# Four-part transformer chain on eight cores: the loads and products of the first two iterations reordered, shifted queries copied by VectorE there

## The chip, the cores and the metric

The kernel runs on the 8 cores of one Trainium2 chip. Each core gets 4 of the 32 sequences (256 tokens of 256 features) and all the weights, and no core talks to another. The metric is the device time of the slowest core in microseconds (us).

## The reference, cut to what matters

```python
x = L0(x)   # (x - mean) * rsqrt(var + eps) * weight + bias + tanh(cond @ lin_w.T + lin_b), then * weight + bias
# L1, with gamma, beta and alpha each cond @ w.T
x = x + a_alpha * attention(gamma * rmsnorm(x) + beta)          # 16 heads of 16, softmax over 256 keys
x = x + f_alpha * (silu(h @ gate_w.T) * (h @ hidden_w.T) @ out_w.T + out_b)      # h: 256, hidden: 1024
# L2: an adapter whose weights depend on the condition
Wd_b = Wd + 0.1 * (cond @ Wdd.T + bdd).reshape(B, 128, 256)     # and Wu_b likewise
x = x + relu(x @ Wd_b.T + bd) @ Wu_b.T + bu
# L3
h = x * ((cond @ norm_w.T + 1) * rsqrt(mean(x * x) + eps))
val, gate = split(h @ up_w.T)                                   # 2 x 1024
x = act_quant(val * gelu(gate)) @ weight_quant(down_w).T + x    # 8-bit activations, three-valued weights
```

`weight_quant` divides by the mean of `abs(down_w)`, rounds, and cuts to -1, 0, 1.

## The kernel before

**Precision.** Most products are made in three passes of a rounded high part and a remainder: `wqkv`, `wo`, `wgh` (gate and hidden), `wout` and `wup` are loaded as float32, ScalarE casts the high part (`..._hi`), and VectorE or GpSimd subtracts it to get the low part (`..._lo`). The loaded matrix lies in the memory of its own low part.

**Iterations.** The program is a software pipeline. `every` runs `iteration(i, ...)` for i from -1 to 5, on each engine its own code, tied by semaphores. In iteration i the attention of sequence i runs in slots 3 to 11 (`pairs`), interleaved with the gate and hidden tiles of sequence i-1 (`ffn`); behind the slots come the front of sequence i+1 (`front`: norm, turned features `xt`, q/k/v products), the adapter and the last layer of sequence i-1, and the output of i-2 (`tail`). In iterations -1 and 0 no feed-forward work exists yet, so these two hold little else than attention, the front and the preparation of weights. Iteration 0's slots work the first attention.

**A slot of attention.** TensorE makes `scores` of one head pair in the bank S (L473), and turns keys and queries of the next pair into TB (`pair_in`, L461), which ScalarE copies out (`pair_out`, L1011). VectorE takes the row maximum (`maximum`, L1369) and writes its negative into a row of `q_st` (L1372). TensorE turns these shifted queries again (`pair_shift`, L488), ScalarE copies them (`shifted_q`, L1016), TensorE makes `key_scores` in ST (L504), ScalarE takes the exponential (`probs`, L1105), and `values` (L518) multiplies by v. A turn into TB waits for the copies of what lay there.

**The adapter's weights.** `hyper_fill(n)`, n from 0 to 15 (L568), multiplies the condition by a 1 MB piece (`hload`, three buffers) of the big matrix; VectorE copies the result to `hout` (`hyper_copy`, L1358), two at a time are stored to DRAM, and later the adapter reads them back as `hyp`. The buffers lie where `wup_hi` and `wup_lo` will be: the loads of `wup` start when all 16 fills are stored. A load into a used buffer waits for the fill three before it (`hyper_done`). Where each fill runs is told by `FILL_AT` (iteration and slot) and by direct calls: 0 to 4 in iteration -1, 5 to 8 in iteration 0's slots, 9 to 12 behind them, 13 to 15 in iteration 1's slots.

**Queues.** All large loads are issued by SyncE in the order of its code (`setup_loads`, `setup_rest`), and a wait in it holds all that follows. `rows` (4 rows of the condition, among them the residual factors) is made by `row_products` (TB) and `setup_gates`, and stored to DRAM before SyncE goes on (`row_steps` 5). `cols` come from `column_products` and `setup_columns`. The three-valued weight is made by VectorE in four passes over `wdn` (128x2048) and one small product, `down_mean`, `down_sum`, `down_quantise`, `down_cut`, `down_trits`, all in iteration -1. GpSimd makes the low parts of `wo`, `wgh` (four pieces of 128x1024) and `wup` (eight of 128x512), and small steps on which others wait: the inverse roots of the norms (`rms`, L1759) and `hl` (L1782), the low part of the hidden tiles.

Of the kernel before, what the change touches and what calls it, by code (L numbers as in the profile page):

```python
# [62 lines left out]
def main_block(nc, ctx, d, t):  # L63
# [101 lines left out]
    half = sb("half", [P, T])  # L165
    warm = sb("warm", [P, 1])
# [7 lines left out]
    def bank(name, n):  # L174
# [25 lines left out]
        first_full c0_first w_loaded table_warm lin_loaded first_steps  # L200
# [10 lines left out]
    FILL_AT = {(0, 5): 5, (0, 7): 6, (0, 9): 7, (0, 11): 8, (1, 5): 13, (1, 6): 14, (1, 7): 15}  # L211
    FILLS_BEFORE_FFN = 13
# [15 lines left out]
    UP_AT = {10: (0, 1), 11: (2, 3)}  # L228
# [72 lines left out]
    def _(sp):  # L301
# [75 lines left out]
        def iteration(i, front, pairs, ffn, tail):  # L377
# [31 lines left out]
            if tail:  # L409
                sp.wait_ge(s["out_ready"], at(c, 2, 2))  # L410
                sp.dma_start(rows_of(d["out"][c]), out_t[:, :, :]).then_inc(s["out_stored"], 16)

        every(iteration)
        sp.wait_ge(s["out_stored"], 16 * SEQS)

    @block.tensor
    def _(pe):
# [90 lines left out]
        def values(i, g):  # L508
# [23 lines left out]
        def column_products():  # L532
# [21 lines left out]
        def hyper_fill(n):  # L554
# [17 lines left out]
        def hidden_tile(b, pairs, tail, f, halves=(0, 1)):  # L572
# [1349 lines left out]
```

## Time and profile before

| | |
|---|---|
| median of 3 runs | 320.31 us (319.92 to 323.83) |
| profiled execution, its own time | 318.77 us |
| its span on the slowest core (core 4) | 317.0 us (other cores 311.3 to 316.9) |
| TensorE busy | 271.2 us, 86% |
| VectorE busy | 192.6 us, 61% |
| ScalarE busy | 173.0 us, 55% |
| GpSimd busy | 89.7 us, 28% |
| bytes moved by DMA | 32.03 MB, nearly all in the first 127 us |

The page divides the span in 40 slices of 7.9 us; TensorE shows full slices from slice 17 on, and gaps only before it, so the stretch to read closely is the first 130 us. Times in the rows below count from the start of the span. "Idle" in square brackets is how long the engine stood before the instruction, and behind the arrow is what released it.

### The profile page before, as it was taken

What the parts mean: (1) busy time and instruction counts of PE and PEld (TensorE: products, weight loads), DVE (VectorE), ACT (ScalarE), POOL (GpSimd) and SP (SyncE); (2) the same over time, 40 slices, a digit from 0 to 9 for tenths busy, and PEclk for the clock granted to TensorE, in tenths of its full rate; (3) what the DMA queues carried; (4) which work ended last, traced back from release to release, by engine and by line L of the source; (5) the groups of instructions that cost most, each with busy time, mean ns of one, the idle gap of its engine ahead of it and who ended that gap; (6) DMA issues with size and microseconds to landing.
All of it is one profiled execution on the core that took longest, in us unless ns stands there. A gap on an engine that the chain in (4) does not pass through costs nothing.

```text
span 317.0 us, 5404 instructions; the slowest of 8 cores (311.3 to 317.0 us)
## 1 busy us (share of the span) xinstructions
PE 271.2 (86%) x2048; PEld 208.9 (66%) x2048; DVE 192.6 (61%) x402; ACT 173.0 (55%) x357; POOL 89.7 (28%) x102
## 2 busy tenths in 40 slices
PE   1498289939888995899998999999999979999994
PEld 0444145416566685788786889877778957899872
DVE  1779546705776835454899726468974235883475
ACT  2334236765576584856586665667756334644422
POOL 4101000475202194953012551120303115044200
PEclk9999857987999997999999999999999999999999
DMA  6987899873997276021000001100000020000000
GB/s 138 333 281 210 239 333 310 273 269 86 177 319 239 62 87 248 0 88 48 1 2 0 35 2 30 41 16 0 3 33 2 2 64 2 2 1 0 2 33 33
DMA packets 10245, 32.03 MB, mean 101 GB/s; under 512 B 1250, under 2 KB 4899, under 8 KB 7660
## 3 DMA queue, kind: packets, MB, share of 16 engines
q1 hardware_dynamic: 9990, 31.62, 33.6%
q8 instruction: 16, 0.26, 0.3%
q10 hardware_dynamic: 230, 0.08, 0.1%
q14 instruction: 9, 0.07, 0.1%
HBM read 29.58 MB, written 2.11 MB: 100 GB/s over the span
## 4 chain that ended last, share of the span: by engine, by line
PE 62%; DVE 12%; DMA 11%; ACT 5%; POOL 4%; issue 3%; SPq 1%; ACTq 0%; DVEq 0%; POOLq 0%
PE M L435 16%; PE TB L424 4%; DMA hload<-in_hyper 4%; PE ST L435 4%; DMA wup_in<-in_wup 4%; PE M L568 3%; PE OB L435 3%; PE S L473 3%; PE OB L518 3%; PE S L424 3%; PE ST L504 3%; PE TB L461 3%; PE OB L424 2%; DVE mx L1369 2%; DMA cond_dup<-in_cond_dup 2%
## 5 line engine op out<-in xcount | busy, mean ns | idle before, releaser
L1782 POOL TENSOR_TENSOR hl<-hf,hh 128x256 fp32r<-128x256 f32 x32 | 24.5, 768 | 80.1 <-ACT hh L1028 79.9
L1369 DVE TENSOR_REDUCE mx<-S 128x4 f32<-128x1024 f32 x32 | 39.0, 1218 | 5.7 <-PE S L473 5.6
L1105 ACT ACTIVATE probs<-ST 128x1024 f32<-128x1024 f32 x32 | 32.9, 1028 | 0.9 <-PE ST L504 0.4
L435 PE MATMUL M<-bh,wgh_hi 128*128 128x256 f32 x96 | 27.2, 306 | 0.0
L568 PE MATMUL M<-hload,cond 128*32 128x512 f32 x128 | 19.8, 694 | 8.3 <-DMA hload<-in_hyper 7.0
L435 PE MATMUL M<-bh,wgh_lo 128*128 128x256 f32 x96 | 24.7, 279 | 0.0
L1016 ACT CAST kq_t<-TB 128x256 fp32r<-128x256 f32 x32 | 11.9, 370 | 22.5 <-PE TB L488 22.3
L1547 DVE SCALAR_TENSOR_TENSOR gp<-th,M 128x256 f32<-128x256 f32 x24 | 10.1, 419 | 21.3 <-ACT th L1091 21.3
L1011 ACT CAST kq_t<-TB 128x512 fp32r<-128x512 f32 x32 | 18.8, 587 | 6.7 <-PE TB L461 6.5
L1759 POOL TENSOR_TENSOR r<-v,half 128x2 f32<-128x2 f32 x15 | 10.5, 700 | 40.0 <-DVE v L1581 39.2
L424 PE MATMUL TB<-wout_hi,hh 128*128 128x256 f32 x56 | 17.4, 311 | 4.4 <-issue 3.2
L435 PEld LDWEIGHTS M<-bh,wgh_hi 128*128 128x128 f32 x96 | 18.0, 187 | 4.6 <-issue 2.1
L435 PE MATMUL M<-bl,wgh_hi 128*128 128x256 f32 x96 | 19.1, 280 | 0.0
L1358 DVE COPY hout<-M 128x512 f32<-128x512 f32 x16 | 11.0, 688 | 13.1 <-PE M L568 13.0
L473 PE MATMUL S<-kq_t 64*128 64x256 f32 x128 | 16.1, 330 | 3.3 <-DVE mx L1369 2.4
L435 PEld LDWEIGHTS M<-bh,wgh_lo 128*128 128x128 f32 x96 | 18.1, 188 | 0.0
L518 PE MATMUL OB<-probs,v_ext 128*32 128x256 f32 x256 | 17.1, 385 | 1.1 <-ACT probs L1105 1.1
L1091 ACT ACTIVATE th<-M 128x256 f32<-128x256 f32 x24 | 9.2, 385 | 15.9 <-PE M L435 15.9
L1028 ACT CAST hh<-hf 128x256 fp32r<-128x256 f32 x32 | 13.0, 406 | 7.1 <-DVE hf L1553 7.0
L504 PE MATMUL ST<-kq_t 64*128 64x256 f32 x128 | 16.7, 340 | 0.2 <-ACT probs L1105 0.2
L473 PEld LDWEIGHTS S<-kq_t 64*128 64x128 f32 x128 | 10.4, 197 | 9.5 <-issue 4.9
L424 PE MATMUL TB<-wout_hi,hl 128*128 128x256 f32 x56 | 16.4, 292 | 0.0
(279 smaller groups left out, 763.6 us busy)
## 6 DMA issues: line engine op xcount, KB each, us to landing
hload<-in_hyper SPq DMA_DIRECT2D x16, 1024.0 KB, 10.4
wgh_in<-in_wgh SPq DMA_DIRECT2D x2, 1024.0 KB, 17.2
wup_in<-in_wup SPq DMA_DIRECT2D x2, 1024.0 KB, 12.5
xin<-in_x SPq DMA_DIRECT2D x4, 256.0 KB, 5.5
wdn<-in_wdn SPq DMA_DIRECT2D x1, 1024.0 KB, 17.5
hyp_scratch<-hout SPq DMA_DIRECT2D x32, 32.0 KB
frow<-rows_scratch SPq DMA_DIRECT2D x4, 256.0 KB, 3.4
wout_in<-in_wout SPq DMA_DIRECT2D x1, 1024.0 KB, 12.7
```

The costliest lines, as they stand in the source:

```text
L424: mm = pe.matmul(out, left(x, k), right(y, k), start=(start and k == 0 and n == 0), stop=(stop and k == chunks - 1 and n == len(PASSES) - 1))
L435: mm = pe.matmul(out, left(x, k), right(y, k), start=(step == 0 and k == 0 and n == 0), stop=(step == 1 and k == chunks - 1 and n == len(p ...
L473: mm = pe.matmul(S[:, h, tt * L:(tt + 1) * L], q_t[own, p % KV_BUFS, tt * P:(tt + 1) * P], k_t[own, p % KV_BUFS, :], start=True, stop=True)
L504: mm = pe.matmul(ST[:, h, kb * L:(kb + 1) * L], k_t[own, p % KV_BUFS, kb * P:(kb + 1) * P], q_t[own, p % KV_BUFS, :], start=True, stop=True)
L518: mm = pe.matmul(OB[32 * j:32 * j + 32, 0, (g % 2) * L:(g % 2 + 1) * L], v_ext[:, kb, 4 * g + j, :], probs[:, (2 * g + j // 2) % P_BUFS, j ...
L568: mm = pe.matmul(fill_bank(n)[g * GROUP:(g + 1) * GROUP, :], cond2[:, :], hload[buf][:, g, :], start=True, stop=True)
L1011: nc.scalar.copy(kq_t[:, buf, :], TB[:, 0, :]).then_inc(s["kq_ready"], 1)
L1016: nc.scalar.copy(q_t[:, p % KV_BUFS, :], TB[:, 0, 0:L]).then_inc(s["qm_ready"], 1)
L1028: nc.scalar.copy(hh[:, f, :], hf[:, f % 2, :]).then_inc(s["hh_ready"], 1)
L1105: A(probs[:, p % P_BUFS, :, :, :].rearrange("p h k q -> p (h k q)"), ST[:, :, :].rearrange("p h n -> p (h n)"), ACT.Exp, scale=SCORE_SCALE ...
L1369: dve.tensor_reduce(mx[:, :, 2 * p:2 * p + 2], S[:, :, :].rearrange("p h (t n) -> p t h n", t=T), AX.X, ALU.max).then_inc(s["max_ready"], 1)
L1782: pool.tensor_tensor(hl[:, f, :], hf[:, f % 2, :], hh[:, f, :], ALU.subtract).then_inc(s["hl_ready"], 1)
```

## The change

Nothing that is computed changes, except that a rounding of one piece at the very end is done by ScalarE instead of VectorE. Moved are:

- **Loads.** The three first `hload` pieces go ahead of `wdn`, `wo` goes ahead of it too, the loads of pieces 3 and 4 are issued ahead of the wait for `rows`, and `wout` is loaded in iteration 0 instead of 1.
- **Iteration -1.** `column_products` is split (4 of its 10 products first, 6 behind the q/k products), `row_products` goes behind the v products, fill 2 behind that, and `pair_in(0)` now waits for the first step of `setup_gates` and for the identities. The weight `wqkv` is cut in three pieces (q/k half 0, q/k half 1, v). The preparation of the three-valued weight leaves this iteration.
- **Iteration 0.** VectorE copies the shifted queries (8 of them) instead of ScalarE. Fills 5 to 9 run in slots 4, 6, 8, 9 and 11. The three-valued weight is prepared in slots 9 to 11 and behind them. GpSimd makes the low parts of `wgh` behind the slots, behind `rms`, instead of among them. ScalarE casts `wout_hi` behind the slots.
- **Iteration 1.** Fills 14 and 15 in slots 5 and 6 (before 13, 14, 15 in slots 5, 6, 7), `wout_lo` in slots 9 and 10 instead of 10 and 11, casts and low parts of `wup` from slot 9 instead of 10.
- **End.** The last output is stored in two halves, its first transposition waits for three instead of four pieces of `h3`, and ScalarE scales one of two pieces before the last rounding.

```diff
-    FILL_AT = {(0, 5): 5, (0, 7): 6, (0, 9): 7, (0, 11): 8, (1, 5): 13, (1, 6): 14, (1, 7): 15}
-    FILLS_BEFORE_FFN = 13
+    FILL_AT = {(0, 4): 5, (0, 6): 6, (0, 8): 7, (0, 9): 8, (0, 11): 9, (1, 5): 14, (1, 6): 15}
+    FILLS_BEFORE_FFN = 14
...
-    UP_AT = {10: (0, 1), 11: (2, 3)}
+    UP_AT = {9: (0, 1), 10: (2, 3), 11: (4, 5)}
+    UP_LOW_AT = {9: (0,), 10: (1,), 11: (2, 3)}
...
                 whole("wqkv")
-                hyper_load(0)
+                for n in range(3):
+                    hyper_load(n)
+                whole("wo")
                 sp.dma_start(wdn.rearrange("p (k n) -> p k n", k=FT), d["wdn"].rearrange("(k p) n -> p k n", p=P)
                              ).then_inc(s["wdn_loaded"], 16)
-                hyper_load(1)
-                hyper_load(2)
+                hyper_run(range(3, 5))
...
                 sp.wait_ge(s["row_steps"], 5)
                 sp.dma_start(d["rows"], rows[:, :, :]).then_inc(s["rows_stored"], 16)
-                whole("wo")
-                hyper_run(range(3, 4))
+                hyper_run(range(5, 6))
...
-                hyper_run(range(7, 13))
+                hyper_run(range(8, 10))
+                whole("wout")
+                hyper_run(range(10, 14))
...
+                if i == 0 and slot == 10:
+                    down_sum()
...
                 if a == 0:
                     hyper_fill(0)
-                    row_products()
...
             if a == 0:
-                hyper_fill(2)
+                column_products(range(2, 5))
...
                 v_project(1, (0, 1)).then_inc(s["v_full"], 1)
+                if a == 0:
+                    row_products()
+                    hyper_fill(2)
+                    pe.wait_ge(s["row_steps"], 4)
+                    pe.wait_ge(s["ident_copied"], 2)
                 pair_in(a, 0)
...
-                if pairs and slot < PAIRS + 2 and slot not in (EARLY + 1, EARLY + 2):
+                if pairs and i > 0 and slot < PAIRS + 2 and slot not in (EARLY + 1, EARLY + 2):
                     shifted_q(i, slot - 2)
...
+            dve.wait_ge(s["tm_full"], at(i, PAIRS, p + 1))
+            dve.tensor_copy(q_t[:, p % KV_BUFS, :], TB[:, 0, 0:L]).then_inc(s["qm_ready"], 1)
...
-                if i == 1 and slot in (10, 11):
-                    out_low(slot - 10)
+                if i == 0 and slot < PAIRS + 2:
+                    shifted_q(i, slot - 2)
+                if i == 1 and slot in (9, 10):
+                    out_low(slot - 9)
+                if i == 0 and slot == 9:
+                    down_mean()
+                if i == 0 and slot == 11:
+                    down_quantise()
+                    down_cut()
...
+            if i == 0:
+                down_trits()
+
...
-                if i == 0 and slot in HIDDEN_AT:
-                    hidden_weight_low(HIDDEN_AT[slot])
...
+            if i == 0:
+                for n in range(HIDDEN_PIECES - 1):
+                    hidden_weight_low(n)
```

In what order the instructions stand on three engines is shown by rows of the two programs. On **SyncE**, the first loads of the program, before (`in_hyper` are the pieces of the adapter's matrix):

```order
L341 DMA small<-in_small 65x1792
L342 DMA w<-in_ln_w 128x256
L343 DMA ident_bd<-in_ident_bd 128x129
L304 DMA wqkv_in<-in_wqkv 128x2x768
L318 DMA hload_67<-in_hyper 128x2048
L346 DMA wdn<-in_wdn 128x8x256
L318 DMA hload_68<-in_hyper 128x2048
L318 DMA hload_69<-in_hyper 128x2048
L361 DMA rows_scratch<-rows 4x1024
L304 DMA wo_in<-in_wo 128x2x256
L318 DMA hload_67<-in_hyper 128x2048
```

and the same stretch of SyncE now:

```order
L309 DMA wqkv_in<-in_wqkv 128x2x768
L323 DMA hload_67<-in_hyper 128x2048
L323 DMA hload_68<-in_hyper 128x2048
L323 DMA hload_69<-in_hyper 128x2048
L309 DMA wo_in<-in_wo 128x2x256
L353 DMA wdn<-in_wdn 128x8x256
L323 DMA hload_67<-in_hyper 128x2048
L323 DMA hload_68<-in_hyper 128x2048
L330 DMA hyp_scratch<-hout 8x1024 x4
L365 DMA rows_scratch<-rows 4x1024
L323 DMA hload_69<-in_hyper 128x2048
L393 DMA xin<-in_x 128x512
```

Pieces 3 and 4 now stand ahead of the store of `rows` and of the input of the next sequence; piece 5 stands where piece 3 stood.

On **VectorE**, from slot 8 of iteration 0 to the first work behind the slots (`xt`, the turned features of sequence 1), before:

```order
L1369 TENSOR_REDUCE mx<-S 128x2x2
L1372 TENSOR_SCALAR q_st<-mx 128x2x2
L1358 COPY hout<-M 128x512 x2
L1363 TENSOR_SCALAR xt<-M,cols 128x256 x2
L1603 RECIPROCAL rden<-S 128x16 x2
```

and now:

```order
L1402 TENSOR_REDUCE mx<-S 128x2x2
L1405 TENSOR_SCALAR q_st<-mx 128x2x2
L1411 CAST kq_t<-TB 128x256
L1391 COPY hout<-M 128x512
L1411 CAST kq_t<-TB 128x256
L1361 TENSOR_REDUCE wsum<-wdn 128x1
L1391 COPY hout<-M 128x512
L1366 TENSOR_SCALAR wmean<-M 128x1
L1369 RECIPROCAL wrec<-wmean 128x1
L1371 TENSOR_SCALAR wdn<-wdn,wrec 128x2048
L1376 TENSOR_SCALAR wdn<-wdn 128x2048
L1391 COPY hout<-M 128x512
```

Behind these follow `L1381 TENSOR_SCALAR wdq<-wdn 128x2048` and `xt`. Two casts of shifted queries and the whole preparation of `wdn` now stand ahead of `xt`.

On **GpSimd**, the same stretch before (`v<-ss,eps` and `r<-v,half` are the inverse root that `xs` waits for):

```order
L1817 TENSOR_TENSOR xf<-xf,c 128x512
L1740 TENSOR_TENSOR wgh_lo<-wgh_in,wgh_hi 128x4x256 x2
L1763 TENSOR_TENSOR v<-ss,eps 128x2
L1759 TENSOR_TENSOR r<-v,half 128x2
L1740 TENSOR_TENSOR wgh_lo<-wgh_in,wgh_hi 128x4x256 x2
```

and now:

```order
L1855 TENSOR_TENSOR xf<-xf,w 128x512
L1859 TENSOR_TENSOR xf<-xf,c 128x512
L1809 TENSOR_TENSOR v<-ss,eps 128x2
L1805 TENSOR_TENSOR r<-v,half 128x2
L1786 TENSOR_TENSOR wgh_lo<-wgh_in,wgh_hi 128x4x256 x4
```

The inverse root has moved ahead of the two first pieces of `wgh_lo`, and all four pieces now follow it.

## Rows read from the trace of the kernel before

**Rows 1.** The page: its head, and one of its costliest groups.
```profile
span 317.0 us, 5404 instructions; the slowest of 8 cores (311.3 to 317.0 us)
L1782 POOL TENSOR_TENSOR hl<-hf,hh 128x256 fp32r<-128x256 f32 x32 | 24.5, 768 | 80.1 <-ACT hh L1028 79.9
```

**Rows 2.** TensorE's waits, 30 to 130 us: waiter, awaited, total us, times, longest.
```profile
PE M L568 <- DMA hload<-in_hyper: 7.0, 1, 7.0
PE M L444 <- ACT xs L1137: 4.6, 1, 4.6
PE TB L424 <- issue: 3.2, 1, 3.2
```

**Rows 3.** The chain that ended last: start us, us, what.
```profile
26.97 13.66 DMA hload<-in_hyper
...
65.12 4.67 POOL wgh_lo L1740 x2
...
112.16 11.42 DMA wup_in<-in_wup
```

**Rows 4.** Windows: stretch, busy us by engine, TensorE clock, DMA share, GB/s.
```profile
46.00:51.00 5.00, 4.23 (x30) 2.67 (x28) 2.79 (x4) 3.58 (x6) 0.00 (x0) 0.50 0.97 313
51.00:56.00 5.00, 4.97 (x56) 2.90 (x52) 3.59 (x13) 3.25 (x6) 0.11 (x1) 0.96 0.97 320
```

**Rows 5.** Timeline of the front: start us, us, engine, line, what, idle before.
```profile
13.11 4.42 PE L539 MATMUL S<-small 64*128 64x4 f32 x20
...
20.37 1.15 PE L530 MATMUL TB<-small 64*4 64x512 f32 x2
20.51 0.69 DVE L1358 COPY hout<-M 128x512 f32<-128x512 f32 x1 [0.54 <-PE M L568]
21.12 0.68 DVE L1621 TENSOR_TENSOR xl<-xt,xh 128x512 fp32r<-128x512 f32 x1
...
40.67 1.93 PE L568 MATMUL M<-hload,cond 128*32 128x512 f32 x8 [7.03 <-DMA hload<-in_hyper]
```

**Rows 6.** Timeline of iteration 0's slots, several engines.
```profile
43.80 1.22 DVE L1369 TENSOR_REDUCE mx<-S 128x4 f32<-128x1024 f32 x1 [0.43 <-PE S L473]
...
45.71 0.37 ACT L1016 CAST kq_t<-TB 128x256 fp32r<-128x256 f32 x1 [0.65 <-PE TB L488]
...
61.75 0.50 PE L504 MATMUL ST<-kq_t 64*128 64x256 f32 x4
```

**Rows 7.** Timeline, VectorE's passes over wdn in iteration -1.
```profile
22.77 2.27 DVE L1328 TENSOR_REDUCE wsum<-wdn 128x1 f32<-128x2048 f32 x1
...
26.61 1.29 DVE L1338 TENSOR_SCALAR wdn<-wdn,wrec 128x2048 f32<-128x2048 f32 x1
...
32.52 0.17 DVE L1372 TENSOR_SCALAR q_st<-mx 128x4 fp32r<-128x4 f32 x1
...
```

**Rows 8.** Timeline of the end of iteration 0's slots and of what follows.
```profile
60.10 1.27 POOL L1817 TENSOR_TENSOR xf<-xf,c 128x512 f32<-128x512 f32 x1
60.41 1.00 DVE L1372 TENSOR_SCALAR q_st<-mx 128x4 fp32r<-128x4 f32 x1
...
64.01 1.03 ACT L992 CAST wgh_hi<-wgh_in 128x1024 fp32r<-128x1024 f32 x1
...
70.69 2.35 POOL L1740 TENSOR_TENSOR wgh_lo<-wgh_in,wgh_hi 128x1024 fp32r<-128x1024 f32 x1
...
72.87 0.99 DVE L1363 TENSOR_SCALAR xt<-M,cols 128x256 f32<-128x256 f32 x2 [7.15 <-PE M L444]
```

**Rows 9.** Timeline of iteration 1: fills 14 and 15 copied, the low parts of wup.
```profile
103.49 0.69 DVE L1358 COPY hout<-M 128x512 f32<-128x512 f32 x1
...
107.40 0.69 DVE L1358 COPY hout<-M 128x512 f32<-128x512 f32 x1
...
124.29 1.28 POOL L1747 TENSOR_TENSOR wup_lo<-wup_in,wup_hi 128x512 fp32r<-128x512 f32 x1 [4.66 <-ACT wup_hi L999]
...
129.66 0.60 PE L444 MATMUL M<-ident_bd,xs 128*128 128x128 f32 x4
```

More of the change, by code:

```diff
@@ L165, in main_block @@
     half = sb("half", [P, T])
+    rounder = sb("rounder", [P, 1])
     warm = sb("warm", [P, 1])
@@ L408, in iteration @@
             setup_rest(i)
-            if tail:
+            if tail and c < SEQS - 1:
                 sp.wait_ge(s["out_ready"], at(c, 2, 2))
                 sp.dma_start(rows_of(d["out"][c]), out_t[:, :, :]).then_inc(s["out_stored"], 16)
+            if tail and c == SEQS - 1:
+                for tt in range(T):
+                    sp.wait_ge(s["out_ready"], at(c, 2, tt + 1))
+                    sp.dma_start(rows_of(d["out"][c])[:, tt, :], out_t[:, tt, :]).then_inc(s["out_stored"], 16)
         every(iteration)
-        sp.wait_ge(s["out_stored"], 16 * SEQS)
+        sp.wait_ge(s["out_stored"], 16 * (SEQS + T - 1))
     @block.tensor
@@ L513, in values @@
                 after(pe, s["y_ready"], at(i, 1, 0))
+            if i == 0 and g == 0:
+                pe.wait_ge(s["col_steps"], 3)
             if g == 2:
@@ L530, in row_products, with column_products @@
             pe.matmul(TB[0:SEQS, 0, :], cond1[0:C, :], roww, start=True, stop=True).then_inc(s["roww_full"], 1)
-        def column_products():
+        def column_products(weights):
             pe.wait_ge(s["small_loaded"], 16)
-            for v in range(5):
+            for v in weights:
                 for k in range(K):
-                    c = (2 * v + k) * SEQS
-                    mm = pe.matmul(S[:, 0, c:c + SEQS], colw[:, v, k * P:(k + 1) * P], cond1[0:C, :], start=True,
+                    c = D + (2 * v + k) * SEQS
+                    mm = pe.matmul(OB[:, 0, c:c + SEQS], colw[:, v, k * P:(k + 1) * P], cond1[0:C, :], start=True,
                                    stop=True)
@@ L945, in _ @@
         first_shift()
-        column_products()
-        pe.wait_ge(s["ident_copied"], 2)
+        column_products(range(2))
+        pe.wait_ge(s["ident_loaded"], 16)
         pe.wait_ge(s["init_dve"], 3)
@@ L967, in setup, with identities @@
             A(rows[:, 0, :], OB[0:SEQS, 0, 0:D], ACT.Tanh).then_inc(s["tanh_ready"], 1)
+            act.wait_ge(s["first_full"], 1)
+            nc.scalar.copy(c0[:, :], ST[:, 0, 0:D]).then_inc(s["c0_first"], 1)
+            act.wait_ge(s["wqkv_loaded"], 16)
+            projection_high(0)
+        def identities():
             act.wait_ge(s["ident_loaded"], 16)
@@ L1084, in iteration @@
                     hidden_high(b, TILE_AT[slot - 1])
-                if pairs and EARLY < slot <= EARLY + 2:
+                if pairs and i > 0 and EARLY < slot <= EARLY + 2:
                     shifted_q(i, slot - 2)
@@ L1127, in iteration @@
                     hidden_weight_high(HIDDEN_AT[slot])
-                if i == 1 and slot == 9:
-                    high("wout")
                 if i == 1 and slot in UP_AT:
@@ L1184, in iteration @@
                 high("wo")
+            if i == 0:
+                high("wout")
             if front:
@@ L1520, in first_input @@
                 dve.tensor_tensor(xf[:, tt, :], xf[:, tt, :], c0[:, :], ALU.add).then_inc(s[ready], 1)
-            for k in range(K):
-                projection_low(k)
+            setup_conditions()
+            projection_low(0)
             setup_columns()
+            projection_low(1)
         def iteration(i, front, pairs, ffn, tail):
@@ L1804, in iteration @@
                     pool.tensor_tensor(hyp[:, :], hyp[:, :], base[:, :], ALU.add).then_inc(s["hyp_ready"], 1)
-                if i == 1 and slot in UP_AT:
-                    up_low(slot - 10)
                 if front and slot == PAIRS - 1:
@@ L1821, in iteration @@
                     rms(1, s["var1_ready"], s["r1_ready"], a)
+                if i == 1 and slot in UP_LOW_AT:
+                    for n in UP_LOW_AT[slot]:
+                        up_low(n)
+            if i == 0:
+                for n in range(HIDDEN_PIECES - 1):
+                    hidden_weight_low(n)
             if ffn:
@@ L1824, in iteration @@
             if i == 1:
-                for n in range(2, UP_PIECES):
+                for n in range(4, UP_PIECES):
                     up_low(n)
```

116 lines of the change are left out of this document (60 added, 56 removed).

## The prediction, made before the changed kernel ran

> **What bounds the kernel now.** I read the page first: the span is 317.0 us [rows 1], and behind the first 130 us TensorE has no gap, so the change can only act through the gaps ahead of that. TensorE's waits there give three large ones [rows 2]: 7.0 us for a load, 4.6 us for `xs`, and 3.2 us ahead of the first product with `wout`. The chain that ended last runs through the same places [rows 3]: the load issued at 26.97, the two pieces of `wgh_lo` from 65.12, and the load of `wup` from 112.16. The windows show what the first stall costs behind itself [rows 4]: from 46 to 51 us TensorE's granted clock is 0.50, the 1.2 GHz level, and from 51 us 0.96. Elsewhere the gaps are under 2 us. The changed order touches all three, so I walk the new order of each engine through these places with the old durations. Four sums of that walk and one for the end make the prediction.
>
> **A: until fill 4 starts (before at 40.67).** TensorE was ready for it at 33.64, since it stood for 7.03 [rows 5], and the piece landed 13.66 us after its issue at 26.97 [rows 3]. The new order issues piece 4 behind fill 1 alone, near 23.5, and four transfers (`rows`, `wo`, the next input, and two reads of `rows`) no longer stand ahead of it. At the rate of 313 to 320 GB/s [rows 4] a 1 MB piece takes about 3.3 us, and I estimate that it lands at 32 to 33. TensorE arrives later than before. It gains: `xl` no longer waits behind the copy of fill 0, which held VectorE until 21.20 [rows 5], about 1 us; and the small product for the mean, with its wait, leaves, about 0.6. It pays: six of ten column products move behind the q/k products, 0.6 x 4.42 = 2.65 us, and the row products, 1.15, now lie between v and `pair_in(0)` with VectorE's copy of them (0.69 for that width) in the path, less some overlap [rows 5]. That is 2.65 + 1.15 - 1.6 = 2.2 without the copy. The walk gives 35.6, about 3 us behind the landing, so no wait. **A = 35.6 - 40.67 = -5.0.** Bounds: -6 if the copy hides, -2 if the piece still arrives three late.
>
> **B: from there to the end of key scores 6 in slot 9 (before 61.75 + 0.50 = 62.25).** Before, this took 21.6 us, about half of it at the 1.2 GHz level, which goes away with its stall. Two things take the place. VectorE now copies the shifted queries: ScalarE needed 0.37 [rows 6], the double width from PSUM takes VectorE 0.69, so about 0.42 each. In these slots VectorE has six maxima with their negatives (1.22 + 0.17 [rows 6, 7]), seven such casts, five copies of fills (0.69) and the statistics of the next input: 8.3 + 2.9 + 3.5 = 14.7 us and about 2.5 for the statistics, 17 of 20. Also the pieces arrive at the DMA's pace: fill 8 moved from slot 11 to slot 9, and piece 8 has 7 MB ahead of it from 32 us on, so it lands near 56, 1 to 2 us after TensorE could use it. Walked slot by slot the stretch takes 22.1 us, to 57.7. **B = +0.5**, between -3 (VectorE's casts all hidden, the pieces early) and +4.
>
> **C: from there to `xt` on VectorE (before 72.87, which is 10.6 us behind 62.25).** Before, `xs` waited for the root on GpSimd, which stood behind 4.67 us of `wgh_lo` [rows 3]. Now the root goes first, and ScalarE is next in line: it casts three pieces of `wgh_hi`, 1.03 each [rows 8], ahead of `xs`. TensorE could turn `xs` at 7.1, and VectorE start `xt` at 8.2 us instead of 10.6. But VectorE has new work ahead of `xt`: the sum of `wdn`, 2.27, two passes of 1.29 and about 1.2 and one of about 1.2 [rows 7]. In iteration -1 GpSimd was nearly idle beside them; here its four `wgh_lo`, 2.35 each alone [rows 8], run at the same time. What such a meeting costs is in [rows 8]: the small negation of a maximum, 0.17 alone [rows 7], took 1.00 at 60.41 and ended at 61.41, just behind GpSimd's addition (60.10 + 1.27 = 61.37). So VectorE waits for the end of the running GpSimd instruction when it works from SBUF to SBUF. The passes over `wdn` do. From its side GpSimd waits too, and the two alternate: pass, piece, pass, piece, pass. With VectorE first I get (times behind key scores 6) pass 3.5 to 4.8, piece to 7.15, pass to 8.4, piece to 10.75, pass to 12.0, `xt` at 12.0: **+1.4**. With GpSimd first, which is only 0.45 us away in the walk, `xt` is at 13.8: +3.2. Without any such wait it would be 8.2: -2.4. I take **C = +1.5**, near the first.
>
> The Trainium skill (SBUF — State Buffer, section "SBUF: two separate sides") says that the port pair that VectorE and GpSimd share is an exclusive lock, held for a whole instruction, and that the loser fully blocks. By that rule C is +1.4 to +3.2, without it -2.4; the trace agrees with the rule in the negation of 1.00 us instead of 0.17 [rows 7, 8].
>
> **D: iteration 1.** The last fill's copy was at 107.40, and the load of `wup` ended at 112.16 + 11.42 = 123.58, 16.2 us later [rows 3, 9]. Fill 15 now takes the place of fill 14, whose copy was at 103.49, so `wup` lands 3.9 us earlier against the slots, at 119.7 on the old axis. The wait of 3.2 for the low part of `wout` [rows 2] is gone from VectorE. But ScalarE now reaches the cast of `wup` in slot 9, near 116, and stands until 119.7, where before it stood in slot 10. Behind it GpSimd's queue holds, in this order: low part 0, `hl`, the addition for `hyp`, the root, low part 1, `hl`, low parts 2 and 3, `hl`. That is 4 x 1.28 + 3 x 0.77 + 1.3 + 0.9 = 9.6 us [rows 1, 9] from 120.4, so 130.0, and TensorE turns `xs` at 130.5; before 129.66 [rows 9]. The first products with `wout` wait for the first of these `hl` until 122.5, about where they stood. So what the change frees here is held by the same load in another place. **D = +0.9**, between -3.2 (the freed wait is kept whole) and +1.5.
>
> **E: the end.** The first transposition needs one piece less of `h3`, and the last store is half as long: **-0.3** as an estimate, 0 to -0.6.
>
> The loads of `wout` and its cast, and fill 13, lie beside other work in iteration 0's second half; without that cover the cast would cost about 2 us on ScalarE.
>
> **Sum.** -5.0 + 0.5 + 1.5 + 0.9 - 0.3 = -2.4 us against the profiled execution, whose own time, 318.77, lies 1.5 below the median 320.31. Against the median that gives **317.9 us**.
>
> **The rivals.**
> - *The freed time is kept.* If the passes over `wdn` do not meet `wgh_lo`, or get in first each time, C is -2.4; if also slots lose nothing, B is -1. Sum -5.0 - 1.0 - 2.4 + 0.9 - 0.3 = -7.8, 312.5 us; with D at 0 it is 311.6. For it: ScalarE is relieved of 8 x 0.37 us, and the clock's fall is shorter. Against it: the measured 1.00 us [rows 8] and VectorE's 17 of 20 us.
> - *The load still comes too late.* The pieces are limited by the DMA at 313 GB/s [rows 4]; if piece 4 or 5 holds TensorE as before, A is -2 and the sum +0.6: 320.9 us. Against it: it is issued over 3 us earlier with less ahead of it.
> - *Slower: the slots of iteration 0 become VectorE's.* If each shifted copy stands behind a maximum and a copy of a fill (1.39 + 0.69) and the next turn into TB waits for it, each of 8 slots is longer by about 0.8, and B is +6.5: sum +3.6, 323.9 us. It decides from 0.3 us per slot beyond my walk on, since that uses up the 2.4. For it: the turn into TB waits for the copy. Against it: TensorE has key scores and scores between the two.
>
> **Chances.** Likeliest case, the gain at the front mostly given back, 0.47, its own range 315.5 to 320. Freed time kept, 0.30. Load late, 0.11. Slower by VectorE, 0.12. Range over all: 312.0 to 323.0; below it a fifth of the second case is left out, above it half of the last. Faster by over 2% (below 313.9; about what a measurement of this kernel tells from no change) has most of the second case, 0.28; slower by over 2% (above 326.7) a third of the last, 0.04; within 2%, 0.68.
>
> **What would show it.** A: in the new profile fill 4 starts near 35.6, with no wait for `hload`, and no stretch at 0.50 clock between 40 and 51. B: key scores 6 end near 57.7, VectorE over 80% busy in the slots, a wait of 1 to 2 us for piece 8. C: the passes over `wdn` in slots 9 to 11 and behind them last up to 3.6 instead of 1.3 us, `xt` starts 12 to 14 us behind key scores 6, at 70 to 71. D: ScalarE waits for `wup` in slot 9 about 3 to 4 us, GpSimd is without a gap from there to `hl` of the last tile. The prediction is wrong if GpSimd's pieces and VectorE's passes run side by side at their own lengths, if `wup` lands before ScalarE asks for it, or if a fill waits more than 3 us for its piece.

## The result and the profile after the change

The changed kernel took 324.48 us (median of 4 runs, 322.92 to 326.48), the kernel before, measured beside it, 320.12 us. The ratio is 1.0148, with a 95% interval of 1.0112 to 1.0184: 1.5% slower, too little for the 2% bound. The prediction was 317.9 us with a range of 312.0 to 323.0, so the result lies above the range, and on the other side of no change. Some executions of any kernel here run slower, with the cores of one die at a lower granted clock: the ratios and intervals leave these out, while the medians count them, which makes e2, e3, e5, e6, e9 and e11 look 0.1 to 0.7 us slower than they are without them, and the trace of e2 is of such an execution (its core 4 lies in the other die).

The page of the new profile, its head (before: [rows 1]):

```profile
span 321.8 us, 5413 instructions; the slowest of 8 cores (318.7 to 321.8 us)
```

TensorE's waits in the same stretch as [rows 2], on core 3, the slowest one, from which all rows of this profile come:

```profile
PE M L579 <- DMA hload<-in_hyper: 6.2, 2, 3.4
...
PE M L453 <- ACT xs L1163: 1.6, 1, 1.6
```

The wait of 7.0 us for one piece has become two of together 6.2 us; that for `xs`, 4.6 before, is down to 1.6. The timeline of TensorE shows which: fills 4, 6 and 8 (L579), key scores 6 (L513), and much later the first product with `wup`.

```profile
36.16 1.06 PE L579 MATMUL M<-hload,cond 128*32 128x512 f32 x8
...
48.92 1.93 PE L579 MATMUL M<-hload,cond 128*32 128x512 f32 x8 [3.36 <-DMA hload<-in_hyper]
...
61.94 1.06 PE L579 MATMUL M<-hload,cond 128*32 128x512 f32 x8 [2.84 <-DMA hload<-in_hyper]
63.34 0.80 PE L513 MATMUL ST<-kq_t 64*128 64x256 f32 x4
...
149.07 0.47 PE L444 MATMUL M<-wup_hi,bh 128*128 128x512 f32 x1
```

SyncE's timeline tells when these pieces were issued: piece 5 at 32.62, piece 6 at 35.62 and piece 8 at 44.27. Piece 6 landed 13.2 us and piece 8 17.6 us behind its issue. `c` (c0 below) and `alpha` are the two small reads of `rows`.

```profile
32.34 0.24 SPq L365 DMA_DIRECT2D rows_scratch<-rows  x1
32.62 0.36 SPq L323 DMA_DIRECT2D hload<-in_hyper  x1
...
34.14 0.33 SPq L398 DMA_DIRECT2D c<-rows_scratch  x1
34.51 1.08 SPq L411 DMA_DIRECT2D alpha<-rows_scratch  x1
35.62 0.58 SPq L323 DMA_DIRECT2D hload<-in_hyper  x1
36.25 5.76 SPq L330 DMA_DIRECT2D hyp_scratch<-hout  x4
42.05 0.67 SPq L314 DMA_DIRECT2D wgh_in<-in_wgh  x1
42.77 0.63 SPq L323 DMA_DIRECT2D hload<-in_hyper  x1
43.45 0.78 SPq L314 DMA_DIRECT2D wgh_in<-in_wgh  x1
44.27 0.48 SPq L323 DMA_DIRECT2D hload<-in_hyper  x1
```

Windows of the same core (the last three columns are granted clock, DMA share and GB/s):

```profile
31.00:35.00 4.00, 3.32 (x29) 1.40 (x28) 2.85 (x4) 1.29 (x3) 0.00 (x0) 1.00 0.46 92
32.00:35.00 3.00, 2.32 (x24) 1.24 (x20) 2.07 (x3) 1.29 (x3) 0.00 (x0) 1.00 0.45 60
35.00:40.00 5.00, 4.63 (x40) 2.64 (x36) 4.59 (x9) 2.80 (x5) 0.00 (x0) 1.00 0.89 241
40.00:44.00 4.00, 3.02 (x28) 1.70 (x26) 3.48 (x6) 2.15 (x4) 0.00 (x0) 1.00 0.71 60
44.00:56.00 12.00, 7.84 (x62) 4.12 (x66) 5.07 (x17) 3.13 (x5) 0.32 (x1) 0.72 1.00 325
56.00:62.00 6.00, 3.12 (x38) 1.33 (x34) 4.13 (x9) 2.51 (x3) 2.90 (x3) 1.00 1.01 358
```

The queue moved 325 to 358 GB/s from 44 us on, but only 92 from 31 to 35, 241 from 35 to 40 and 60 from 40 to 44.

VectorE between key scores 6 and `xt`, and GpSimd beside it (before: [rows 7, 8]):

```profile
67.38 3.10 DVE L1371 TENSOR_SCALAR wdn<-wdn,wrec 128x2048 f32<-128x2048 f32 x1
70.52 3.27 DVE L1376 TENSOR_SCALAR wdn<-wdn 128x2048 f32<-128x2048 f32 x1
73.71 0.68 DVE L1391 COPY hout<-M 128x512 f32<-128x512 f32 x1
74.31 2.77 DVE L1381 TENSOR_SCALAR wdq<-wdn 128x2048 bf16<-128x2048 f32 x1
77.01 0.98 DVE L1396 TENSOR_SCALAR xt<-M,cols 128x256 f32<-128x256 f32 x2
```
```profile
66.34 0.70 POOL L1805 TENSOR_TENSOR r<-v,half 128x2 f32<-128x2 f32 x1
67.01 8.99 POOL L1786 TENSOR_TENSOR wgh_lo<-wgh_in,wgh_hi 128x1024 fp32r<-128x1024 f32 x3
```

Each pass over `wdn`, 1.2 to 1.3 us alone, takes 1.5 to 2 us more, and GpSimd's three pieces take 8.99 us, where three times 2.35 would be 7.05 [rows 8]. In iteration 1 these are ScalarE's row for `wup` and TensorE's turn of `xs` (before: [rows 9]):

```profile
122.97 1.14 ACT L1023 CAST wup_hi<-wup_in 128x512 fp32r<-128x512 f32 x2 [1.53 <-DMA wup_in<-in_wup]
```
```profile
133.75 1.05 PE L453 MATMUL M<-ident_bd,xs 128*128 128x128 f32 x4
```

The windows behind `xt` and behind that turn show a lower clock; on the slowest core before it was 1.00 in both places (76 to 79 and 129 to 134 us):

```profile
79.50:84.50 5.00, 5.00 (x17) 4.02 (x16) 1.99 (x6) 1.75 (x4) 2.38 (x1) 0.60 0.65 256
133.00:138.00 5.00, 5.00 (x23) 5.00 (x24) 1.00 (x2) 2.23 (x5) 3.27 (x3) 0.50 0.00 0
```

### The profile page after: what moved, and what is told of

It reads as the page before. It is cut to its first block, busy times and chain, and to the rows that moved or that the text cites. A ratio compares the mean times of both kernels' runs of the same rounds, so it can differ in the third digit from the quotient of the medians.

```text
span 321.8 us, 5413 instructions; the slowest of 8 cores (318.7 to 321.8 us)
## 1 busy us (share of the span) xinstructions
PE 273.0 (85%) x2048; PEld 210.0 (65%) x2048; DVE 197.8 (61%) x411; ACT 171.4 (53%) x352; POOL 91.6 (28%) x102
## 4 chain that ended last, share of the span: by engine, by line
PE 60%; DVE 11%; DMA 9%; POOL 6%; ACT 5%; issue 4%; SPq 4%; DVEq 0%; POOLq 0%; ACTq 0%
PE M L444 15%; DMA hload<-in_hyper 5%; PE ST L444 5%; PE TB L433 5%; PE S L433 5%; DMA wqkv_in<-in_wqkv 3%; PE OB L444 3%; PE OB L529 2%; PE OB L433 2%; PE ST L513 2%; PE M L579 2%; PE ST L433 2%; PE S L482 2%; SPq L330 2%; POOL wup_lo L1793 2%
## 5 line engine op out<-in xcount | busy, mean ns | idle before, releaser
L579 PE MATMUL M<-hload,cond 128*32 128x512 f32 x128 | 19.6, 689 | 9.8 <-DMA hload<-in_hyper 6.2
L1593 DVE SCALAR_TENSOR_TENSOR gp<-th,M 128x256 f32<-128x256 f32 x24 | 10.1, 419 | 22.1 <-ACT th L1115 22.1
L529 PE MATMUL OB<-probs,v_ext 128*32 128x256 f32 x256 | 18.9, 416 | 0.0
L482 PE MATMUL S<-kq_t 64*128 64x256 f32 x128 | 15.3, 315 | 3.1 <-DVE mx L1402 2.4
L513 PE MATMUL ST<-kq_t 64*128 64x256 f32 x128 | 16.6, 339 | 0.0
L433 PE MATMUL TB<-wout_lo,hh 128*128 128x256 f32 x56 | 16.3, 291 | 0.0
L433 PEld LDWEIGHTS TB<-wout_hi,hh 128*128 128x128 f32 x56 | 11.2, 201 | 7.2 <-POOL hl L1828 6.4
## 6 DMA issues: line engine op xcount, KB each, us to landing
wgh_in<-in_wgh SPq DMA_DIRECT2D x2, 1024.0 KB, 12.9
wout_in<-in_wout SPq DMA_DIRECT2D x1, 1024.0 KB, 16.9
```

The costliest lines, as they stand in the source:

```text
L433: mm = pe.matmul(out, left(x, k), right(y, k), start=(start and k == 0 and n == 0), stop=(stop and k == chunks - 1 and n == len(PASSES) - 1))
L482: mm = pe.matmul(S[:, h, tt * L:(tt + 1) * L], q_t[own, p % KV_BUFS, tt * P:(tt + 1) * P], k_t[own, p % KV_BUFS, :], start=True, stop=True)
L513: mm = pe.matmul(ST[:, h, kb * L:(kb + 1) * L], k_t[own, p % KV_BUFS, kb * P:(kb + 1) * P], q_t[own, p % KV_BUFS, :], start=True, stop=True)
L529: mm = pe.matmul(OB[32 * j:32 * j + 32, 0, (g % 2) * L:(g % 2 + 1) * L], v_ext[:, kb, 4 * g + j, :], probs[:, (2 * g + j // 2) % P_BUFS, j ...
L579: mm = pe.matmul(fill_bank(n)[g * GROUP:(g + 1) * GROUP, :], cond2[:, :], hload[buf][:, g, :], start=True, stop=True)
```

## The experiments

All times are medians beside the kernel before, which gave 320.4 to 320.7 us in these sessions. All but e5, e8, e11 and e12 differ from the changed kernel (324.5) by one edit. Where an experiment is compared with the changed kernel, the two were measured at different times, each beside the kernel before, and the difference counts where the intervals of the two ratios lie apart. The orders of SyncE's transfers are written as lists, other edits as cuts from the code.

**e1: the small reads behind piece 7.**

```diff
@@ SyncE, iteration 0
-   c0; alpha; piece 6; store 2-3; wgh 0; piece 7; wgh 1; piece 8
+   piece 6; store 2-3; wgh 0; piece 7; c0; alpha; wgh 1; piece 8
```

> The changed kernel, but in iteration 0 the two small reads of `rows` (c0 and alpha, 128 packets of 1 KB each) are issued behind piece 7 instead of ahead of piece 6. Theory 1 (the sum of bytes and small packets ahead of piece 8 sets the end of the slots): piece 6 lands near 45 instead of 48.8, fill 6 waits under 1 us instead of 3.4, but piece 8 still lands near 61.9, so fill 8 waits about 6 us and the time stays within 1 us of the changed kernel's 324.5. Theory 2 (each wait costs by itself, half clock behind it included): 3 to 4 us faster, 320.5 to 321.5. Theory 3 (the slots are VectorE's, not the load's): no change of either wait's place, 324.5.

Measured: 324.33 us, ratio 1.0132 (1.0092 to 1.0173). Fill 6 did not wait; the whole wait moved to fill 8, where theory 1 wanted it:

```profile
PE M L584 <- DMA hload<-in_hyper: 7.0, 1, 7.0
```

So here the wait of fill 6 had no price of its own. What counted was when piece 8 lands: fill 8 starts at 59.2 us in the mean over the eight cores, at 59.6 in the changed kernel.

**e2: the pieces first.**

```diff
-   c0; alpha; piece 6; store 2-3; wgh 0; piece 7; wgh 1; piece 8; store 4-5; piece 9
+   piece 6; piece 7; store 2-3; piece 8; c0; alpha; wgh 0; store 4-5; wgh 1; piece 9
```

> The changed kernel, but SyncE issues in iteration 0 piece 6, piece 7, the store of fills 2 and 3, piece 8, then c0, alpha, wgh 0, the store of fills 4 and 5, wgh 1, piece 9. The bytes are the same. Theory 1 (the order of the transfers makes the waits): piece 6 lands near 45, piece 7 near 49, piece 8 near 53, no fill waits over 1 us, TensorE's clock stays at 0.9 or more between 46 and 60, key scores 6 end at 58 to 59 instead of 64.1, and the time is 5 to 6 us shorter: 318.5 to 319.5; if wgh, which then lands near 60, becomes late for ScalarE's casts, 1 to 2 us of it are lost. Theory 3 (the slots are VectorE's or TensorE's own): key scores 6 end at 62 or later, gain under 2 us, 322.5 to 324.5.

Measured: 317.2 us, ratio 0.9899 (0.9852 to 0.9947), 7.3 us under the changed kernel, more than theory 1 asked. On core 4 fill 8 no longer waits for its piece, only 1.25 us for VectorE's copy of the fill before it; fill 9 now waits for its own, and the clock stays up from 44 to 56 us:

```profile
54.52 1.07 PE L587 MATMUL M<-hload,cond 128*32 128x512 f32 x8 [1.25 <-DVE hout L1399]
...
63.57 1.94 PE L587 MATMUL M<-hload,cond 128*32 128x512 f32 x8 [4.59 <-DMA hload<-in_hyper]
```
```profile
44.00:56.00 12.00, 9.99 (x102) 5.12 (x102) 8.81 (x24) 5.63 (x7) 3.23 (x3) 1.00 0.99 242
```

Key scores 6 end at 56.3 us, on that core and in the mean over the eight, instead of 62.2 in the mean, and close to the 57.7 that the prediction wanted. That is 5.9 of the 7.3 us. Another 1.1 comes from C, since `xt` starts 11.8 us behind them in the mean instead of 12.9: `wgh` now lands later, so two of the three passes over `wdn` (1.29 and 1.23 us) run before GpSimd has anything to subtract.

**e3: no meeting of VectorE and GpSimd.**

```diff
             if i == 0:
+                pool.wait_ge(s["down_steps"], 3)
                 for n in range(HIDDEN_PIECES - 1):
                     hidden_weight_low(n)
```

> The changed kernel, but GpSimd starts its low parts of wgh only when VectorE's last pass over wdn is done; nothing else is moved. Theory 1 (VectorE from SBUF to SBUF and GpSimd wait for each other): the three passes take about 1.3, 1.2 and 1.2 us instead of 3.10, 3.27 and 2.77, `xt` starts near 71.8 instead of 77.0, TensorE's half-clock stretch behind it shrinks, and the time is 4 to 5.5 us shorter: 319 to 320.5; if `xl` or another small step then meets the low parts instead, up to 2.3 us of it come back. Theory 2 (the passes are slow for another cause, such as the loads that run beside them): the passes stay near 3 us and the time at 324.5.

Measured: 320.84 us, ratio 0.9985 (0.9946 to 1.0024), 3.7 us under the changed kernel.

```profile
68.66 1.29 DVE L1371 TENSOR_SCALAR wdn<-wdn,wrec 128x2048 f32<-128x2048 f32 x1
69.98 1.23 DVE L1376 TENSOR_SCALAR wdn<-wdn 128x2048 f32<-128x2048 f32 x1
71.73 1.22 DVE L1381 TENSOR_SCALAR wdq<-wdn 128x2048 bf16<-128x2048 f32 x1
72.92 1.00 DVE L1396 TENSOR_SCALAR xt<-M,cols 128x256 f32<-128x256 f32 x2
74.79 1.16 DVE L1668 TENSOR_TENSOR xl<-xt,xh 128x512 fp32r<-128x512 f32 x1
```

The passes are back at their own length, though the loads still run beside them, so theory 2 falls. `xl`, 0.68 before, met the delayed low parts and took 1.16, the small loss that was expected; the time lies 0.3 us above the range of theory 1.

**e4: ScalarE copies the shifted queries.** The edit takes `shifted_q` from VectorE's slots and `i > 0` out of ScalarE's two conditions.

> The changed kernel, but ScalarE copies the shifted queries of iteration 0 again, as before the change. Theory 1 (both engines have room, the slots wait for pieces 6 and 8): the same two waits, time 324.5 within 0.7. Theory 2 (VectorE's copies lengthen the slots): key scores 6 end 2 us or more earlier and the time is 322.5 or less.

Measured: 325.93 us, ratio 1.0187 (1.0148 to 1.0226); the interval overlaps that of the changed kernel, but the time lies 0.7 us above the range that theory 1 gave. The same two waits stand, 7.0 us together, and key scores 6 end at 63.0 us in the mean, not earlier. So the slots were not longer because of VectorE's copies: the rival with B at +6.5 had the right size for a wrong cause.

**e5: e2 and e3 together.**

> e2 and e3 together: the pieces first on SyncE, and GpSimd's low parts of wgh behind the last pass over wdn. Theory 1 (two causes that add up where they still lie behind each other): in e2 two of the three passes had already run alone, since wgh landed later, so e3's part is worth only what is left of it: 0 to 1.5 us under e2's 317.2, so 315.7 to 317.2. Theory 2 (both are independent and full): 324.5 - 7.3 - 3.7 = 313.5.

Measured: 317.23 us, ratio 0.9903 (0.9867 to 0.9939): nothing beyond e2. The parts do not add up, since e2 had already parted two of the passes from GpSimd.

**e6: fills later.**

```diff
-    FILL_AT = {(0, 4): 5, (0, 6): 6, (0, 8): 7, (0, 9): 8, (0, 11): 9, ...
+    FILL_AT = {(0, 5): 5, (0, 7): 6, (0, 9): 7, (0, 10): 8, (0, 11): 9, ...
```

> The changed kernel with fills 5 to 8 in slots 5, 7, 9 and 10 instead of 4, 6, 8 and 9; SyncE's order is untouched. Theory 1 (what stands ahead of piece 8 on the queue sets the time of fill 8, wherever it stands): fill 6 waits less or not at all, piece 7 and 8 come no earlier, fill 8 still ends near 63 to 65, and the time stays at 324 to 326; fill 9 in slot 11 waits for its piece in addition. Theory 2 (the slots were only placed one too early): both waits vanish and it is 4 to 6 us faster, 319 to 320.5.

Measured: 320.87 us, ratio 0.9995 (0.9951 to 1.0040), between the two theories. Five waits for pieces are left:

```profile
PE M L579 <- DMA hload<-in_hyper: 5.7, 5, 2.5
```

They take as long as the two before, but attention stands ahead of them: key scores 6 end at 55.7 in the mean over the cores instead of 62.2, and the wait lies where VectorE's passes lie too. `xt` comes 4.4 us earlier. Theory 1 was too strict here: fill 8 starts at 59.4 us in the mean, as before the edit, so the queue sets when it runs, and the placement decides what is held behind it.

**e7: `wup` as before.** Besides the two tables, the casts of pieces 4 and 5 and the low parts from 2 on go behind the slots.

```diff
-    UP_AT = {9: (0, 1), 10: (2, 3), 11: (4, 5)}
-    UP_LOW_AT = {9: (0,), 10: (1,), 11: (2, 3)}
+    UP_AT = {10: (0, 1), 11: (2, 3)}
+    UP_LOW_AT = {10: (0,), 11: (1,)}
```

> The changed kernel with the casts and low parts of wup in iteration 1 from slot 10 on, as before, instead of from slot 9. My prediction's step D (the same load holds ScalarE one slot earlier, so nothing is gained): within 1 us of 324.5. Rival (the earlier slot is what made the stretch from the last fill to `xs` 1 us shorter than before): 1 to 2 us slower, 325.5 to 326.5. Rival the other way (ScalarE stood for it): 1 us faster.

Measured: 321.68 us, ratio 1.0044 (1.0023 to 1.0064), 2.8 us under the changed kernel, nearly three times what the rival had asked. On core 7:

```profile
78.05 0.98 DVE L1399 TENSOR_SCALAR xt<-M,cols 128x256 f32<-128x256 f32 x2
```
```profile
131.62 0.60 PE L453 MATMUL M<-ident_bd,xs 128*128 128x128 f32 x4
```

From `xt` of one iteration to the turn of `xs` in the next it is 53.6 us, in the changed kernel 133.75 - 77.01 = 56.7, before 129.66 - 72.87 = 56.8 [rows 8, 9]. In the mean over the eight cores it is 53.7, 57.5 and 56.1. In slot 9 of the changed kernel ScalarE stood 1.53 us for `wup` and cast two pieces (1.14) ahead of a tile and of `probs`, and four low parts stood in GpSimd's queue ahead of the last `hl` instead of two; which of the two did more is not shown.

**e8: a reordered kernel.** e2's order, piece 10 ahead of `wout`; fill 9 behind the turn of `xs` and fill 10 behind `qk_project(0)`; ScalarE scales `xs` before it casts `wgh`; GpSimd's low parts wait for `xl`.

> A candidate that should beat both: e2's order on SyncE, with piece 10 ahead of wout too; fill 9 out of slot 11 and behind the turn of `xs`, fill 10 behind the first q/k products; ScalarE scales `xs` ahead of its casts of wgh; GpSimd's low parts of wgh wait for `xl`. By theory 1 it takes away the wait of 4.6 us for piece 9 that e2 still has, ScalarE's wait for wgh (2.3 us) and every meeting of VectorE's passes with GpSimd: `xt` near 63.5 instead of 68.3, 3 to 5 us under e2's 317.2: 312 to 314. If the low parts of wgh, then near 65 to 75, or the later casts become late for iteration 1's first tile, it is 315 to 317.

Measured: 314.93 us, ratio 0.9839 (0.9801 to 0.9877), 1.6% faster than the kernel before and about 3% faster than the changed one, 1 to 3 us short of the hope. `xt` starts 6.8 us behind key scores 6 on every core, against 12.9 in the mean in the changed kernel:

```profile
61.22 1.23 DVE L1394 TENSOR_SCALAR wdq<-wdn 128x2048 bf16<-128x2048 f32 x1
62.36 0.99 DVE L1409 TENSOR_SCALAR xt<-M,cols 128x256 f32<-128x256 f32 x2
```

**e9: the small reads behind piece 8**, with c0 and alpha issued behind piece 8 and the next store, nothing else moved.

> The changed kernel, but the two small reads of `rows` in iteration 0 are issued behind piece 8 instead of ahead of piece 6 (in e1 they stood between pieces 7 and 8). In the changed kernel the queue moved 60 GB/s from 40 to 44 us, while these reads ran, against 302 to 358 GB/s before and behind; that is 4 x (1 - 60/320) = 3.2 us of the queue. Theory 1: piece 6 lands near 45 and piece 8 near 58.5 instead of 61.9, fill 6 does not wait, fill 8 waits about 3.5 us, and the time is 3 to 4 us shorter than 324.5: 320.5 to 321.5. Theory 2 (the dip has another cause, such as the stores of the fills): piece 8 still lands at 61 to 62 and the time is as in e1, 324.3.

Measured: 322.34 us, ratio 1.0045 (1.0006 to 1.0084), 2.1 us under the changed kernel. Piece 8 came when it should (fill 8 starts at 56.8 us in the mean over the cores instead of 59.6); the time gained less than its 3 to 4 us, and c0 now comes late for GpSimd, which waits for it 6.94 us:

```profile
58.78 1.08 PE L585 MATMUL M<-hload,cond 128*32 128x512 f32 x4 [4.26 <-DMA hload<-in_hyper]
```
```profile
61.61 1.28 POOL L1865 TENSOR_TENSOR xf<-xf,c 128x512 f32<-128x512 f32 x1 [6.94 <-DMA c<-rows_scratch]
```

In the place of the dip, 40 to 44 us, the queue moved 258 GB/s, and the dip went where the reads went:

```profile
56.00:62.00 6.00, 3.22 (x18) 1.21 (x22) 0.81 (x2) 0.08 (x1) 0.39 (x1) 0.57 0.98 207
```

**e10: the loads of iteration -1 in their old order.**

```diff
-   pieces 0, 1, 2; wo; wdn; pieces 3, 4; [wait for rows] rows; piece 5
+   piece 0; wdn; pieces 1, 2; [wait for rows] rows; wo; pieces 3, 4, 5
```

> The changed kernel with the loads of iteration -1 in their old order: wdn ahead of pieces 1 and 2, pieces 3 and 4 and wo behind the wait for `rows`. All engines' other work as changed. Theory 1 (the end of iteration 0's slots is set by the bytes on the queue, not by when TensorE is ready): fill 4 waits 4 to 6 us, the step A of the prediction is lost, but piece 8 lands only as much later as the queue stood empty longer, 0 to 3 us, so the time is 324.5 to 327.5. Theory 2 (A's gain is kept to the end in full): 324.5 + 4.5 = 329 or more.

Measured: 334.37 us, ratio 1.0448 (1.0388 to 1.0509), 5 us beyond even what theory 2 gave as its least.

```profile
26.00:31.00 5.00, 5.00 (x35) 4.08 (x32) 1.81 (x7) 1.08 (x2) 0.00 (x0) 1.00 0.00 0
31.00:36.00 5.00, 2.28 (x14) 0.55 (x12) 1.69 (x3) 0.00 (x0) 0.00 (x0) 1.00 0.06 7
```

The queue stood empty for 10 us. TensorE's longest wait there was not for a piece: ScalarE stood at its cast of `wo`, whose load was now behind the wait for `rows`, and TensorE stood for ScalarE's copy of keys and queries behind that cast. For fills 3 and 4 together it waited 0.8 us on the profiled core, where 4 to 6 had been expected.

```profile
37.80 0.62 ACT L1006 CAST wo_hi<-wo_in 128x512 fp32r<-128x512 f32 x1 [8.81 <-DMA wo_in<-in_wo]
39.45 0.80 PE L482 MATMUL S<-kq_t 64*128 64x256 f32 x4 [6.17 <-ACT kq_t L1035]
```

I had reckoned with 0 to 3, from the old place of the row products; the change moved them behind v, so `rows` is ready only at 33 us and everything behind that wait comes later. So the new product order needs the new load order, `wo` included, and this run does not tell what piece 4's earlier load is worth by itself.

**e11: e8 with e7's edit.**

> e8 with the casts and low parts of wup in iteration 1 back in slot 10, as in e7. Theory 1 (e7's 2.8 us come from ScalarE's wait for wup and GpSimd's queue in slot 9, which e8 still has, and more so, since its slots come earlier against the last store): 2.5 to 4 us under e8's 314.9: 311 to 312.5. Rival (e8 is bound by the last fills' stores and the landing of wup, wherever the casts stand): 314 to 315.

Measured: 314.20 us, ratio 0.9785 (0.9727 to 0.9843). Not distinguishable from e8, and so nearer the rival: e7's 2.8 us do not add in full.

**e12: half of `wgh` in the dry stretch.** e11 with `wgh` 0 issued behind piece 4, ahead of the wait for `rows`.

> e11 with the first half of wgh issued ahead of SyncE's wait for `rows`, where the queue runs dry (92 GB/s from 31 to 35 us in the changed kernel). Theory 1 (the dry stretch costs 4 x (1 - 92/320) = 2.9 us of the queue): pieces 6 to 8 land no later than in e8, piece 9 and the second half of wgh 2 to 3 us earlier, fill 9 no longer waits 2.8 us: 1.5 to 3 us under e11. Rival (piece 5 now lands behind it and fill 5 waits, or the waits further back take it up): 0 to 1 us slower than e11.

Measured: 314.41 us, ratio 0.9821 (0.9737 to 0.9905): no difference from e11. The stretch was filled (335 GB/s from 31 to 35 us on the profiled core), and fill 9, which in e11 waited 1.9 to 3.2 us on every core, waits at most 0.5. But fill 5 waits on three cores (0.4 to 2.0 us), key scores 6 end 2.5 us later in the mean (57.5 against 55.0), and the stretch from `xt` to the turn of `xs` is 3.1 us shorter: what was lost in iteration 0 came out of waits behind it.

## Why the prediction failed, step by step

The profiled execution grew from 317.0 to 321.8, +4.8 us, where -2.4 was predicted. By the same marks in both traces (slowest core of each):

| step | predicted | measured |
|---|---|---|
| A, until fill 4 starts | -5.0 | 36.16 - 40.67 = -4.5 |
| B, to the end of key scores 6 | +0.5 | 64.14 - 36.16 - 21.58 = +6.4 |
| C, to `xt` | +1.5 | 77.01 - 64.14 - 10.62 = +2.2 |
| D, to the turn of `xs` in iteration 1 | +0.9 | 56.74 - 56.79 = 0.0 |
| from there to the first product with `wup` | none | 15.32 - 14.16 = +1.2 |
| E, to the end | -0.3 | 172.73 - 173.18 = -0.5 |
| sum | -2.4 | +4.8 |

(The first product with `wup` was at 143.82 before.) The slowest core is core 4 in one trace and core 3 in the other. In means over all eight cores the six steps are -4.3, +5.5, +2.2, +1.4, +1.1 and -0.5 (+5.6 before rounding): the same picture but for D, which is 1.4 us longer there and not unchanged.

**A was right**: fill 4 starts within 0.6 us of the walk, without a wait, at full clock (36.16; granted clock 1.00 from 31 to 44 us). But it was taken for a gain that can be kept. In the kernel before, core 4 stood 7.0 us for the load, and the load went on meanwhile; a TensorE that arrives earlier only meets the next piece earlier.

**B is the step that failed.** Its sentence was that piece 8 "has 7 MB ahead of it from 32 us on, so it lands near 56, 1 to 2 us after TensorE could use it". It landed at 61.9. The bytes were about right: 255 GB/s over 29.9 us are 7.6 MB. The rate was not. The sum took 313 to 320 GB/s throughout; against 320, the stretches from 32 us on give:

- 32 to 35 us, where the queue had run dry, since SyncE stood in the wait for `rows` until 32.3: 3 x (1 - 60/320) = 2.4 us lost;
- 35 to 40 us: 5 x (1 - 241/320) = 1.2 us lost;
- 40 to 44 us, where the two small reads of `rows` ran, 256 KB in all: 4 x (1 - 60/320) = 3.25 us lost;
- from 44 us on the rates were above 320, which gives 0.9 us back.

Together that is 6.0, and piece 8 was 5.9 late. On the other cores SyncE passed the wait for `rows` at 29.9 to 31.4 us, and fill 8 starts at 59.6 us in the mean over all eight. The part of the reads is shown by e9 (piece 8 at 58.8), the part of the order by e2. For the dry stretch I have the window alone: in e12, on another kernel, filling it moved waits but not the time. The kernel before had the slow reads too:

```profile
31.00:35.00 4.00, 2.64 (x24) 1.26 (x22) 3.65 (x6) 1.69 (x3) 0.00 (x0) 1.00 0.55 137
```

Issued at 25.21 and 25.58 us, they landed near 36 and stood ahead of piece 4. So they were a part of what I read as one wait of 7.0 us, by the same sum about 4 x (1 - 137/320) = 2.3 us of it, as an estimate; the wait did not show what it was made of. The Trainium skill (DMA: Bandwidth & Descriptors, section "Queues, rings and completion order") says that each DMA engine consumes descriptors in ring order; the trace of e1, where the whole wait moves from piece 6 to piece 8, agrees with it. My rival of a late load looked only at pieces 4 and 5. One of the prediction's own signs of being wrong, a fill that waits over 3 us, was met by fill 6 (3.36).

The walk of the slots themselves was right: 38.45 to 44.86, three key scores, at 2.5 to 3.5 us a slot without a wait for VectorE. In e2, where no fill waits for its piece up to there, core 4 took 56.31 - 35.56 = 20.8 us for the stretch that was walked at 22.1, with VectorE busy for 16.6 of them (17 of 20 had been expected). In the changed kernel VectorE was busy for 16.9 of 28.0 us: its work was the same, the slots were longer. The half clock that I had counted as gone came back behind the two waits (0.72 from 44 to 56 us); it is part of the 6.4.

**C was right in mechanism and short by 0.7.** VectorE and GpSimd took turns, as the 1.00 us for a small negation had told [rows 8]; e3 shows it by taking the meeting away (-3.7 us). But the order was that of my other case, which I had priced at +3.2: GpSimd got in first, by 0.37 us, and all three passes, not two, waited for a piece. Why it came to +2.2 and not +3.2 is not shown. By the rule of the Trainium skill (SBUF — State Buffer, section "SBUF: two separate sides") it was to be +1.4 to +3.2, and the trace agrees with +2.2. What I had not priced is what comes behind such a gap: the q/k products ran at a clock of 0.60 (79.5 to 84.5 us), where before it was 1.00.

**D was right in size and wrong in its reason.** +0.9 had been predicted; it is 0.0 between the two slowest cores and +1.4 in the mean over the eight. ScalarE waited 1.5 us instead of 3 to 4. I had held that the freed time is bound by the load of `wup` wherever the casts stand; e7 shows that it was bound by the casts' new slot: with them left in slot 10, D is -2.4 in the mean and -3.2, my lower bound, on the slowest core. The 1.2 us behind that stretch, at half clock (0.50 from 133 to 138), was in no term; on cores 0, 1 and 5 the clock stayed at 1.00 there.

**E** came out at -0.5, inside its bounds; no run undid the changes at the end, so what it is made of is not shown.

Of the rivals, the first did not happen: the freed time was not kept. The second, a load that still comes too late, was the right mechanism at the wrong pieces, and priced at 320.9 instead of 324. The third had 323.9, for a cause that e4 excludes.

## What to carry to other kernels

A stall for a load hides how full the queue is: before a piece is moved forward in the consumer's order, add up the whole queue to the last piece that the new order needs, with its dry stretches and small transfers at the rates that windows show, not the piece at the stall alone. Where two engines exclude each other, move the work that nobody waits for behind the work on the path, as e3 and e8 did with one wait. Try the parts of a change one by one: here three of them (the order of the transfers in iteration 0, the low parts of `wgh`, the casts of `wup`), altered alone, were worth 7.3, 3.7 and 2.8 us, and they do not add up. Where the cores differ, read a step from all of them: between the two slowest cores D looked unchanged, and it was 1.4 us longer.

## What the runs showed of the hardware

- Two reads of 128 KB, each a single row of 1 KB copied to 128 partitions, held the queue for four microseconds at 60 GB/s, at a DMA share of 0.71 (40 to 44 us, core 3), and its rate fell wherever they stood (207 GB/s at a share of 0.98 from 56 to 62 us in e9). Moved behind piece 8, they let it land 3.1 us earlier (58.8 instead of 61.9). Why they are slow was not tried.
- An issue is not free: SyncE took 5.76 us to issue four stores at 36.25 (2.6 to 5.8 on the eight cores), and 1.3 us when the reads stood behind them (1.3 to 2.2, e1). The reads ahead of them do not explain it alone, since the kernel before had the same order and took 1.5 to 3.1 us. The cause was not tried.
- VectorE's cast from PSUM kept its 0.41 us and its copy of a fill its 0.68 beside GpSimd's work (in the changed kernel, at 59.19 and 73.71 us), while its passes from SBUF to SBUF took 2.8 to 3.3 instead of 1.2 to 1.3 us beside it.
